# The causal convolution of two state-space layers as four shifted matmuls per bank, with the taps folded into the projection weights

### What is the reference?

```python
zxbcdt = u @ W_in.T
xBC = zxbcdt[..., D_INNER:D_INNER + CONV_DIM]
xp = jnp.pad(xBC, ((0, 0), (D_CONV - 1, 0), (0, 0)))
xc = conv_b + sum((xp[:, w:w + l, :] * conv_w[:, w] for w in range(D_CONV)))
xBC = jax.nn.silu(xc)
```

### What was edited?

The taps, halved, are multiplied into the projection weights once for each layer, by one VectorE operation (four sets of weights, one for each tap). A bank is then the sum of four matmuls over the same input, shifted by 0 to 3 tokens, accumulated in PSUM; at the sequence's start the shifted ones are cut. ScalarE reads the bank twice, for the value with bias and for its tanh, and VectorE has the last operation alone left. The padded rows, halo copies and memsets go. The taps now come broadcast to all partitions: 4 x 512 columns more of weights for the first layer, loaded after the others, and 4 x 384 for the last.

```diff
+    k.end("first")
+    k.add("m0_wc", 4 * 512)
...
-    load_part(k, 0, k.w_all[:, 0:ends[0]])
+    load_cols(k, 0, ends["first"], k.w_all, k.w_in[0])
     weights_ready(k, sp, 0)
     for i in range(NBLK):
         sp.wait_ge(k.x_in[i], 16)
+    load_cols(k, ends["first"], ends[0], k.w_all[:, ends["first"]:ends[0]], k.taps_in)
...
     def conv(nb, ch, c0):      # TensorE
         bank = k.banks.take(pe, (m.name, "in", nb, ch), m.act, "conv_in", nb, ch)
-        matmul(k, bank, m.xbc[:, ch * P:(ch + 1) * P], m.xT[m.rows, c0:c0 + BLK]).then_inc(*m.pe.up("in", nb, ch))
+        pe.wait_ge(*m.folded)
+        for s in range(4):
+            w = m.wc[:, (3 - s) * m.NCH * P + ch * P:(3 - s) * m.NCH * P + (ch + 1) * P]
+            cut = s if nb == 0 else 0
+            out, lo = (bank[:, 0:BLK - cut], c0 + s) if m.back else (bank[:, cut:BLK], c0 + cut - s)
+            mm = matmul(k, out, w, m.xT[m.rows, lo:lo + BLK - cut], start=(s == 0), stop=(s == 3))
+        mm.then_inc(*m.pe.up("in", nb, ch))
...
     def conv(nb, ch, c0):      # ScalarE
+        n, bank = nb * m.NCH + ch, k.banks.see((m.name, "in", nb, ch))
         act.wait_ge(*m.pe.at("in", nb, ch))
-        if nb == 0:
-            act.wait_ge(*m.dve.at("state", 0))
-        else:
+        if nb:
             act.wait_ge(*m.pe.at("out", nb * TB - 1))
-            act.wait_ge(*m.dve.at("conv", nb - 1, ch))
-        act.e.activation(m.pre[ch][:, m.data], k.banks.see((m.name, "in", nb, ch)), ACT.Copy).then_inc(*m.act.up("conv_in", nb, ch))
-        act.wait_ge(*m.act.at("conv_in", nb, ch))
-        act.e.activation(m.cv[ch], m.pre[ch][:, m.tap(0):m.tap(0) + BLK], ACT.Identity, bias=m.cb[:, ch:ch + 1],
-                         scale=m.cw[:, 4 * ch:4 * ch + 1]).then_inc(*m.act.up("tap0", nb, ch))
-        act.wait_ge(*m.dve.at("halo", nb, ch))
-        act.e.activation(m.pre[ch][:, m.data], m.cv[ch], ACT.Tanh).then_inc(*m.act.up("conv_tanh", nb, ch))
+        act.e.activation(m.cv[ch], bank, ACT.Identity, bias=m.cb[:, ch:ch + 1])
+        if n >= 2:
+            act.wait_ge(*m.dve.at("conv", (n - 2) // m.NCH, (n - 2) % m.NCH))
+        act.e.activation(m.th[n % 2], bank, ACT.Tanh, bias=m.cb[:, ch:ch + 1]).then_inc(*m.act.up("conv_in", nb, ch))
...
     def conv(nb, ch, c0):      # VectorE
-        o = m.cv[ch]
-        dve.wait_ge(*m.act.at("tap0", nb, ch))
-        for j in (1, 2, 3):
-            dve.then(dve.e.scalar_tensor_tensor(o, m.pre[ch][:, m.tap(j):m.tap(j) + BLK], m.cw[:, 4 * ch + j:4 * ch + j + 1], o,
-                                                ALU.mult, ALU.add))
-        dve.e.tensor_copy(m.pre[ch][:, m.halo], m.pre[ch][:, m.edge]).then_inc(*m.dve.up("halo", nb, ch))
         late.append(ch)
...
     def conv_end(nb, ch):      # VectorE
...
-            dve.wait_ge(*m.act.at("conv_tanh", nb, c))
-            dve.e.scalar_tensor_tensor(m.cv[c], m.pre[c][:, m.data], 1.0, m.cv[c], ALU.add, ALU.mult).then_inc(*m.dve.up("conv", nb, c))
+            dve.wait_ge(*m.act.at("conv_in", nb, c))
+            dve.e.scalar_tensor_tensor(m.cv[c], m.th[(nb * m.NCH + c) % 2], 1.0, m.cv[c], ALU.add, ALU.mult).then_inc(*m.dve.up("conv", nb, c))
...
+def dve_fold_taps(dve, signals, taps, w):
+    taps = split(taps, 4)
+    dve.e.scalar_tensor_tensor(taps, taps, 0.5, again(w, 4), ALU.mult, ALU.mult).then_inc(*signals.up("folded"))
...
+    dve.wait_ge(k.taps_in, 32)      # first layer, behind its layernorm
+    dve_fold_taps(dve, m.dve, weight(k, "m0_wc"), weight(k, "m0_xbc"))
...
+    dve_fold_taps(k.dve, k.norm[3].dve, weight(k, "m3_wc"), weight(k, "m3_xbc"))      # last layer, ahead of its layernorm
```

More of the change, by code:

```diff
@@ L44, in layout @@
         k.add(name, cols)
-    for name, cols in (("m0_zdt", 260), ("m0_xbc", 512), ("m0_cw", 16), ("m0_cb", 4), ("m0_dtb", 4),
+    for name, cols in (("m0_zdt", 260), ("m0_xbc", 512), ("m0_cb", 4), ("m0_dtb", 4),
                        ("m0_alog", 4), ("m0_D", 4), ("m0_nw", 2), ("m0_out", 256),
@@ L62, in layout @@
     k.end(2)
-    for name, cols in (("m3_nw", 1), ("m3_zdt", 130), ("m3_xbc", 384), ("m3_cwf", 12), ("m3_cwb", 12),
+    for name, cols in (("m3_nw", 1), ("m3_zdt", 130), ("m3_xbc", 384), ("m3_wc", 4 * 384),
                        ("m3_cbf", 3), ("m3_cbb", 3), ("m3_dtbf", 2), ("m3_dtbb", 2), ("m3_alogf", 2),
@@ L251, in core @@
     k.w_in = [ctx.enter_context(nc.semaphore(f"w_in{i}")) for i in range(6)]
+    k.taps_in = ctx.enter_context(nc.semaphore("taps_in"))
     k.out_sem = ctx.enter_context(nc.semaphore("out_written"))
@@ L320, in load_part, with load_cols @@
     a, b = k.pack.ends[part - 1] if part else 0, k.pack.ends[part]
+    load_cols(k, a, b, dst, k.w_in[part])
+def load_cols(k, a, b, dst, landed):
     mid = (a + b) // 2
     for lo, hi in ((a, mid), (mid, b)):
-        k.sp.e.dma_start(dst[:, lo - a:hi - a], k.w_dram[:, lo:hi]).then_inc(k.w_in[part], 16)
+        k.sp.e.dma_start(dst[:, lo - a:hi - a], k.w_dram[:, lo:hi]).then_inc(landed, 16)
 def matmul(k, out, lhsT, rhs, start=True, stop=True):
@@ L698, in mamba_plan @@
     m.state = [a.f32(DI), a.f32(DI)]
-    m.pre = [a.f32(516) for _ in range(m.NCH)]
+    m.th = [a.f32(BLK) for _ in range(2)]
     m.cv = [a.f32(BLK) for _ in range(m.NCH)]
@@ L708, in mamba_plan @@
     m.so = a.f32(TPB * D).rearrange("p (t d) -> p t d", d=D) if so is None else so
[L709 to L712, removed]
     return m
@@ L927, in head @@
         dve.e.tensor_scalar(seg, seg, 0.0, None, ALU.min).then_inc(*m.dve.up("seg_min"))
-        for ch in range(m.NCH):
-            dve.step(dve.e.memset(m.pre[ch][:, m.halo], 0.0))
         dve.e.memset(m.state[0], 0.0).then_inc(*m.dve.up("state", 0))
@@ L1051, in mixer0_plan @@
     m.xT, m.input_ready = k.xnT, lambda line: all_xnT(k, line, 0, (2 * batch, 2 * batch + 1))
-    m.zdt, m.xbc, m.cw, m.cb = (weight(k, "m0_" + n) for n in ("zdt", "xbc", "cw", "cb"))
+    m.zdt, m.wc, m.cb = (weight(k, "m0_" + n) for n in ("zdt", "wc", "cb"))
+    m.folded = k.norm[0].dve.at("folded")
     m.dtb, m.alog, m.A, m.Dh, m.out = weight(k, "m0_dtb"), weight(k, "m0_alog"), k.m0_A[batch], weight(k, "m0_D"), k.m0_out
@@ L2813, in direction_plan @@
     m.input_ready = input_ready
-    m.zdt, m.xbc = weight(k, "m3_zdt", rows), weight(k, "m3_xbc", rows)
-    m.cw, m.cb, m.dtb = weight(k, "m3_cw" + n), weight(k, "m3_cb" + n), weight(k, "m3_dtb" + n)
+    m.zdt, m.wc = weight(k, "m3_zdt", rows), weight(k, "m3_wc", rows)
+    m.folded = k.norm[3].dve.at("folded")
+    m.cb, m.dtb = weight(k, "m3_cb" + n), weight(k, "m3_dtb" + n)
     m.alog, m.A, m.Dh, m.out = weight(k, "m3_alog" + n), R.A[d][batch], weight(k, "m3_D" + n), R.out[d]
@@ L2969, in dve_layer3 @@
     weights_ready(k, k.dve, 3)
-    dve_halve(k.dve, k.norm[3].dve, (weight(k, "m3_zdt")[:, 0:P], *(weight(k, "m3_c" + n) for n in ("wf", "wb", "bf", "bb")),
+    dve_halve(k.dve, k.norm[3].dve, (weight(k, "m3_zdt")[:, 0:P], *(weight(k, "m3_c" + n) for n in ("bf", "bb")),
                                      weight(k, "f3_down")[:, 8 * P:9 * P]))
+    dve_fold_taps(k.dve, k.norm[3].dve, weight(k, "m3_wc"), weight(k, "m3_xbc"))
     dve_layernorm(k, 3, L.norm)
@@ L3029, in dve_layer0 @@
     weights_ready(k, dve, 0)
-    dve_halve(dve, m.dve, (weight(k, "m0_zdt")[:, 0:256], weight(k, "m0_cw"), weight(k, "m0_cb")))
+    dve_halve(dve, m.dve, (weight(k, "m0_zdt")[:, 0:256], weight(k, "m0_cb")))
     dve_layernorm(k, 0, L.norm)
@@ L3143, in weights @@
     w["m0_xbc"] = W[:, 256:768]
-    w["m0_cw"] = chunks(a["L0_attn_conv_w"])
+    w["m0_wc"] = every(a["L0_attn_conv_w"].T)
     w["m0_cb"] = a["L0_attn_conv_b"].reshape(4, P).T
@@ L3183, in weights @@
     w["m3_xbc"] = both[:, 128:512]
+    taps = [every(a[f"L3_attn_{d}_conv_w"].T) for d in "fb"]
+    w["m3_wc"] = np.concatenate([taps[0][0:64], taps[1][64:128]], axis=0)
     for d in "fb":
-        w["m3_cw" + d] = chunks(a[f"L3_attn_{d}_conv_w"])
         w["m3_cb" + d] = a[f"L3_attn_{d}_conv_b"].reshape(3, P).T
```

### What did one profiled run look like?

One profiled execution on the slowest core, in us unless ns is written; L12 is line 12 of the kernel. 1 busy time (PEld: TensorE's weight loads), 2 busy tenths in 40 slices (PEclk: granted clock), 3 DMA queues, 4 the chain that ended last, 5 costly groups with the idle time before them and its releaser, 6 DMA issues.

```text
span 1955.5 us, 24780 instructions
## 1 busy us (share of the span) xinstructions
PE 1374.2 (70%) x8846; PEld 882.7 (45%) x8846; DVE 1092.8 (56%) x3052; ACT 720.2 (37%) x1632; POOL 332.9 (17%) x440
## 2 busy tenths in 40 slices
PE   4388548598663577778778888963972665796795
PEld 4165446487663333433343444422541333463363
DVE  4755665334555667766555466631325656666677
ACT  2355423343111234454523444560431123343342
POOL 0032252411453100000021000023003000230132
PEclk9689777799886678798968899985995756897698
DMA  9000000210013000000100000001100000000000
GB/s 308 0 1 1 1 1 19 62 47 20 22 28 137 7 1 1 1 1 1 44 14 20 20 13 13 9 22 33 33 23 18 1 0 1 1 1 0 1 1 22
DMA packets 44567, 46.44 MB, mean 24 GB/s; under 512 B 3744, under 2 KB 40864, under 8 KB 43168
## 3 DMA queue, kind: packets, MB, share of 16 engines
q1 hardware_dynamic: 38240, 35.41, 5.5%
q0 software_dynamic: 4096, 8.40, 1.5%
q10 hardware_dynamic: 2112, 1.05, 0.2%
HBM read 28.32 MB, written 16.52 MB: 23 GB/s over the span
## 4 chain that ended last, share of the span: by engine, by line
PE 37%; DVE 21%; ACT 8%; issue 3%; POOL 2%; DMA 0%; POOLq 0%; ACTq 0%; DVEq 0%
PE banks L327 31%; PE banks L331 4%; DVE weights L2371 3%; DVE arena L940 3%; ACT arena L2449 2%; DVE arena L2055 1%; PE banks L2294 1%; ACT arena L852 1%; POOL sorted L1615 1%; ACT arena L1984 1%; POOL xn L1632 1%; ACT weights L2301 1%; DVE arena L1836 1%; DVE arena L1839 1%; DVE arena L949 1%
## 5 line engine op out<-in xcount | busy, mean ns | idle before, releaser
L327 PE MATMUL banks<-arena 128*128 128x128 f32 (+5 forms) x3274 | 434.3, 331 | 66.9 <-POOL arena L1388 25.7
L327 PEld LDWEIGHTS banks<-arena 128*128 128x128 f32 (+3 forms) x3274 | 322.8, 189 | 152.2 <-issue 97.7
L327 PE MATMUL banks<-weights 128*128 128x128 f32 (+12 forms) x1418 | 269.8, 345 | 20.2 <-DVE weights L2371 5.8
L327 PE MATMUL banks<-arena,weights 128*32 128x512 f32 (+11 forms) x1204 | 177.1, 506 | 99.4 <-DVE arena L919 50.1
L331 PE MATMUL banks<-weights,arena 128*128 128x128 f32 (+1 forms) x688 | 132.0, 303 | 125.0 <-DVE arena L949 73.3
L327 PE MATMUL banks<-weights,arena 128*128 128x128 f32 (+4 forms) x1200 | 195.1, 316 | 20.1 <-ACT arena L883 8.5
L327 PEld LDWEIGHTS banks<-weights 128*128 128x128 f32 (+5 forms) x1418 | 131.2, 151 | 169.4 <-issue 123.6
L2371 DVE TENSOR_REDUCE weights<-banks 128x1 f32<-128x512 f32 (+5 forms) x344 | 184.0, 596 | 33.5 <-PE banks L327 33.2
L2449 ACT ACTIVATE arena<-banks 128x512 f32<-128x512 f32 x288 | 153.6, 605 | 87.8 <-PE banks L327 87.1
L327 PEld LDWEIGHTS banks<-weights,arena 128*128 128x128 f32 (+2 forms) x1200 | 148.2, 182 | 77.5 <-issue 38.6
L331 PEld LDWEIGHTS banks<-weights,arena 128*128 128x128 f32 (+1 forms) x688 | 86.6, 154 | 160.5 <-issue 103.2
(11 more groups left out here) (372 smaller groups left out, 1833.6 us busy)
## 6 DMA issues: line engine op xcount, KB each, us to landing
arena<-w_in SPq DMA_DIRECT2D x2, 2048.0 KB, 9.5
sorted<-s SPq DMA_DIRECT2D x2, 1472.0 KB, 21.1
results<-arena SPq DMA_DIRECT2D x46, 64.0 KB, 1.5
sorted<-s SPq DMA_DIRECT2D x1, 2560.0 KB, 25.4
arena<-sorted SPq DMA_DIRECT2D x5, 512.0 KB, 4.3
results<-arena SPq DMA_DIRECT2D x20, 128.0 KB, 1.8
xnT<-sorted SPq DMA_DIRECT2D x10, 256.0 KB, 3.0
weights<-w_in SPq DMA_DIRECT2D x1, 2148.5 KB, 13.2
```

Source lines behind the costliest of these rows:

```text
L327: return k.pe.e.matmul(out, lhsT, rhs, start=start, stop=stop, skip_group_check=True)
```

### How long did it take before?

| | |
|---|---|
| time, median of 3 runs | 1948.1 us (1947.52 to 1950.66) |
| the profiled execution's own time | 1956.95 us |
| its span | 1955.5 us, 24780 instructions |
| PE (TensorE matmul) busy | 1374.2 us, 70% |
| DVE (VectorE) busy | 1092.8 us, 56% |
| ACT (ScalarE) busy | 720.2 us, 37% |
| POOL (GpSimd) busy | 332.9 us, 17% |
| tap multiply-adds (L940) | 120, in 40 to 240 us and in 1570 to 1843 us |

### What was predicted before the run?

Where the change acts, a hand-over between ScalarE and VectorE, not TensorE, was taken as the bound. Sum: 1948 - 78 - 40 + 50 + 5 = 1885 us, 8 in 10 between 1848 and 1922 us.

### Faster or slower?

The edit saved 0.85% of the run time.

| | before | after |
|---|---|---|
| time, median of 4 runs each | 1947.81 us (1946.82 to 1950.66) | 1931.61 us (1930.32 to 1933.18) |
| ratio | | 0.9915 (0.9898 to 0.9932) |
| the profiled execution's own time, its span | 1956.95, 1955.5 us | 1930.32, 1929.0 us |
| PE busy, instructions | 1374.2 us, 8846 | 1466.0 us, 9086 |
| DVE busy | 1092.8 us | 1000.3 us |

The kernel became 16 us faster (0.85%), where 63 us were forecast, and lies outside the range. Measured again later, the ratio came out as 0.9862 (0.9821 to 0.9904): the changed kernel took 1932.2 us as here, the kernel before 1961.8 us. The spans of the two profiled executions differ by more, 26.5 us, since that of before lies 9 us over its median.

The account below looks back on a forecast made before the run.

Parts of the forecast that it names:

- The saving: Vector chain removed from the convolution: about 78 us less in the last layer, 40 us less in the first.
- the fold: Multiplying taps into the weights on VectorE adds about 2.8 + 2.1 us, nearly all exposed; counted as 5 us.
- The exposed cost of the added matmuls: Three more matmuls per bank in first and last layers: 99 us of TensorE, half of it, 50 us, exposed.
- With fewer gaps its clock should rise: TensorE's granted clock in the convolution stretches, 0.61 to 0.74 before, should rise; no size given.
- The rival for slower: First layer's saving hidden, every added matmul in TensorE's order at its low clock: 1983 us; chance of slower 0.05.

### Why was the prediction too hopeful?

**The main cause.** The float32 matmuls that replace the taps cost 93 us, which is most of the 115 us that the rest of the change gave. The kernel with one matmul per bank instead of four took 1838.7 us, the changed kernel 1931.6 us.

**The saving was right.** The prediction counted 78 us in the last layer and 40 us in the first for the vector chain, less 5 us for the fold, 113 us in all. With one matmul per bank instead of four, the rest of the change in place, the span is 115 us shorter than before, 71 us of it in the last layer and 46 in the first; by medians it is 109 to 123 us, since the kernel before itself took 1948 us in one measurement and 1962 us in another. The two folds take 2.28 and 2.70 us, 5 us as said, and the first one starts without a wait for the later load of the taps.

**The exposed cost of the added matmuls was put at 50 us and measured 93 us: this is the step that failed.** The prediction took 48 matmuls at 0.71 us and 72 at 0.90 us for 99 us of TensorE and counted half of it as exposed. Three things were wrong in that term. First, the number: 48 records of 64x512 for 24 banks are two records for each float32 matmul, so the change adds 240 records and not 120 (instructions on TensorE rose from 8846 to 9086). Second, the price, in the other direction: successive records overlap, so a mean duration times a count is too much. 48 records of 899 ns would be 43 us where the row itself says 31.3 us busy, and 128 of 709 ns 91 us where it says 74.0. By busy time a record is 0.65 and 0.58 us, and the 240 come to 94 + 56 = 150 us. Third, the half: with 75 us exposed the sum would be 1948 - 78 - 40 + 75 + 5 = 1910 us, still 22 us short, since 93 of 150 us are nearly two thirds. TensorE's busy time over the whole span rose by less, 110.5 us from one matmul per bank to four and 91.8 us from before to after, with a higher granted clock (0.837 against 0.810 before). That this is near the 99 us of the prediction is luck: half of the number at too high a price. Of those 110.5 us, 93 are in the time.

**The bound moved, and the idle time was no room.** In the convolution stretches TensorE is now busy 45 of 54, 56 of 60, 91 of 100 and 91 of 94 us, and ScalarE waits for it. The second matmul of a bank cost 25 us in all, the third and fourth 34 us each. That before TensorE was idle 142 of 330 us in these stretches did not make room for them: put into the kernel before with nothing removed, they cost 68 us. Why they don't hide there is a reading of the program and was not tested apart: a bank's hand-over to ScalarE starts only behind its last matmul, and TensorE works in a fixed order.

**"With fewer gaps its clock should rise" held for the first layer and half for the last.** The granted clock rose from 0.61 and 0.74 to 0.84 and 0.94 in the first layer's stretches, but only from 0.62 and 0.70 to 0.69 and 0.82 in the last's, with TensorE busy over 90% of the time. The last layer's matmuls use 64 of the 128 rows. With the same count and columns over all 128 rows, the clock rose to 0.82 and 0.98 and the kernel took 1905.5 us, 27 us less. In the first layer, the reverse: over 64 rows instead of 128 the layer took 20 us more, 16 us of it in the first two passages of 16 records. In the second the clock was 0.94 with either number of rows. So in these runs the rows in use matter for when the clock leaves its low level, and what they cost depends on where it stands.

**The rival for slower** (1983 us) put all 99 us on TensorE's order and the first layer's saving at nothing. The exposed 93 us came close to its 99, by the same luck as above; the first layer's 46 us did not vanish, and that kept the change faster.

What stays open: why a busy TensorE with half of the rows is left at 1.2 GHz in some passages and not in others. No run separates the rows from the 16-row and two-column matmuls that share the last layer's stretches, and a part of the 27 us can be a shift of the clock of the kind told at the end, 17 us for an unchanged layer.

### What carries over to other kernels?

Before a vector operation is traded for matmuls, count the records a matmul of that type leaves in the trace, and take as its price the busy time of such a group divided by the calls in the source; a mean duration times a count is too much where records overlap. In float32 a 512-column matmul here took 0.86 us at full clock and 1.7 us at the low one, about as much as the vector operation that it replaced (0.76 us), or twice that. Idle time of the engine that takes the work over is not free room when it lies inside a chain of hand-overs; ask where in the bank's own chain the new work stands. Where the data allow a contraction over all 128 rows, try it even at equal matmul count: here it was worth 27 us in the last layer, while in a stretch of the first layer that stood at the high clock 64 rows cost nothing.

### What did the runs show of the hardware?

The clock was held low in passages where TensorE had no gap. In the changed kernel's last layer (TensorE alone: length, busy, granted clock):

```profile
1546.00:1552.00 6.00, 5.42 (x24) 0.50 0.00 0
1552.00:1558.00 6.00, 6.00 (x10) 0.50 0.01 1
1558.00:1564.00 6.00, 6.00 (x13) 0.50 0.00 0
1564.00:1570.00 6.00, 4.25 (x8) 0.50 0.00 0
1570.00:1576.00 6.00, 6.00 (x22) 0.50 0.00 0
1576.00:1582.00 6.00, 6.00 (x10) 0.50 0.00 0
```

From 1546.6 us on these windows, all at 1.2 GHz, hold one gap, of 1.75 us ahead of 1569.6 us; the work is matmuls of 16 and 2 columns and of 16 and 64 rows, with some of 512 and 128 columns over all rows between. The Trainium skill (TensorE: Matmul & The Clock Gate, What's actually happening) says that the throttled state is the default and that activity releases it. The runs agree in part. Where TensorE worked little, 7.9 of 20 us in 1500 to 1520 us of the changed kernel, the clock was at the low level, 0.50. But a TensorE that is busy in the trace's sense was left at that level too, in the windows above, and with half of the rows in the first layer, where 16 records took 13.98 us and with all rows 8.09.

Once high, the clock can stay high over the same 64-row matmuls. The profiled execution of the kernel with half rows in the first layer took 1934.5 us, as did one more of ten, where the others took 1949 to 1952 us. Its second convolution stretch of the last layer, shifted by 20 us, ran at full clock:

```profile
1750.00:1835.00 85.00, 80.20 (x296) 41.22 (x295) 34.52 (x81) 29.00 (x68) 11.37 (x26) 1.00 0.00 1
```

The last layer took 430.8 us there and 447.4 us in the changed kernel, for the same instructions. A layer's time can thus move by 17 us through the clock that it happens to be granted, more than the 16 us of the change. The kernel before shows such a scatter too, 1948 to 1965 us in the later runs. The mean granted clock points the same way there, 0.809 in the executions at 1948 us and 0.799 to 0.805 in those over 1961 us, but does not order those between; the cause is not shown.
